# A cross network's Gram product, cut into two half-height matmuls in two PSUM banks

### What is the reference?

```python
e = jnp.stack([tbl_f[ids[:, f]] for f in range(39)], axis=1)      # 512 x 39 x 16
x0 = xk = e
for W in (f0, f1, f2):                       # 39*39, 128*39, 128*39 rows, 128 columns
    z = jnp.einsum('bfd,bgd->bfgd', x0, xk).reshape(b, f * g, d)
    xk = jnp.einsum('bpd,pm->bmd', z, W)
    outs.append(xk)
z = jnp.sum(jnp.concatenate(outs, axis=1), axis=-1)               # 512 x 384
h = jnp.maximum(jnp.concatenate([z, dense_ctx], axis=1) @ W_top1 + b_top1, 0.0)
h = jnp.maximum(h @ W_top2 + b_top2, 0.0)
y = h @ W_top3
```

### What was edited?

The Gram product of a tile becomes two matmuls: partitions 0 to 63 (samples 0 to 3 of the tile) and 64 to 127 (samples 4 to 7), each 160 columns wide, the first into psg as before, the second into the last 160 columns of the bank pst. The spread scalars are 4 samples wide instead of 8, as both halves use the same columns. Since pst is now shared, the four turned tiles lie 39 columns apart instead of 117, TensorE waits for the last copy of pst before it turns, and for the scalar copies before it writes a Gram product. ScalarE copies the Gram product in two pieces. The tables that place work in the block are different in some entries, and the MLP at the end uses other banks.

```diff
--- before.py
+++ after.py
@@ -39,6 +39,7 @@
 TB = BB // TILES
 SHIFTS = (F + 1) // 2
 SPT = 3
+HB = TB // 2
 L0T = -(-SHIFTS // SPT)
 ROWS = SPT * F
 FPC = 4
@@ -58,7 +59,7 @@
 assert all(p.count("a") == SLOTS and p.count("d") <= SLOTS for p in PATTERN)
 
 
-L0_AT = {(0, 6): [0], (0, 8): [1], (1, 2): [2], (1, 3): [3], (1, 7): [4], (2, 1): [5], (2, 3): [6]}
+L0_AT = {(0, 6): [0], (0, 7): [1], (1, 0): [2], (1, 6): [3], (1, 9): [4], (2, 3): [5], (2, 4): [6]}
 L0_AT_FIRST = {(1, 6): [0], (1, 8): [1], (2, 0): [2], (2, 2): [3], (2, 4): [4], (2, 6): [5], (2, 8): [6]}
 TURN_AT = (0, 8)
 TURN_AT_FIRST = (1, 5)
@@ -69,18 +70,18 @@
 L0_END = 6
 NS = len(SPLIT)
 HIGHS, LOWS = 4, 4
-ZH_AT = {(0, 0): 3, (0, 4): 4, (1, 2): 5, (1, 3): 6}
+ZH_AT = {(0, 0): 3, (0, 2): 4, (1, 3): 5, (1, 4): 6}
 ZH_EARLY_AT = {(2, 2): 0, (2, 5): 1, (3, 5): 2}
 assert sorted([*ZH_AT.values(), *ZH_EARLY_AT.values()]) == SPLIT
 
 
 SUM_AT = (2, 0)
 SUM_AT_FIRST = (3, 0)
-HIGH_AT = {(2, 3): 0, (3, 1): 1, (3, 4): 2}
+HIGH_AT = {(2, 2): 0, (3, 0): 1, (3, 4): 2}
 HIGH_AT_FIRST = {(3, 2): 0, (3, 3): 1, (3, 5): 2}
-LOW_AT = {(2, 3): 0, (3, 1): 1, (3, 3): 2}
+LOW_AT = {(2, 2): 0, (3, 1): 1, (3, 3): 2}
 LOW_AT_FIRST = {(3, 1): 0, (3, 2): 1, (3, 3): 2}
-SCALARS_AT = {(2, 3): 0, (3, 1): 1, (3, 2): 2}
+SCALARS_AT = {(1, 0): 0, (2, 0): 1, (3, 3): 2}
 PIECES = [(0, 2), (2, 4), (4, L0T)]
 FIRST_PIECES = [(0, 1), (1, 3), (3, 5), (5, L0T)]
 LAST = BB * (F - FPC * (CH - 1))
@@ -142,7 +143,7 @@
         wt3_sb = sb("wt3_sb", [128, H2T])
         bt1_sb = sb("bt1_sb", [128, H1T])
         bt2_sb = sb("bt2_sb", [128, H2T])
-        mask_sb = sb("mask_sb", [128, TB])
+        mask_sb = sb("mask_sb", [128, HB])
         ident_sb = sb("ident_sb", [128, ROWS])
 
         ids_sb = sb("ids_sb", [128, (NBLK + 1) * CH], I32)
@@ -163,7 +164,7 @@
         parts = sb("parts", [128, 2, SLOTS, GF * M])
         cur1 = sb("cur1", [128, 2, M])
 
-        x0d = sb("x0d", [128, 2, TB, FX])
+        x0d = sb("x0d", [128, 2, HB, FX])
         gram = sb("gram", [128, FX, B])
         s0 = sb("s0", [128, B])
 
@@ -210,6 +211,7 @@
         ps0 = ctx.enter_context(nc.psum_tensor("ps0", [128, 512], F32))
         pst = ctx.enter_context(nc.psum_tensor("pst", [128, 512], F32))
         psg = ctx.enter_context(nc.psum_tensor("psg", [128, 512], F32))
+        psh = pst[:, 512 - HB * FX:512]
 
         ids_in, w0_in, w1_in, const_in, mlp_in, wt2_in, w2a_in, w2b_in = (
             sem(n) for n in ("ids_in", "w0_in", "w1_in", "const_in", "mlp_in", "wt2_in", "w2a_in", "w2b_in"))
@@ -380,8 +382,8 @@
                 if t >= 2 or not starts(b):
                     pool.wait_ge(g2_done, T - 1)
                 pool.tensor_tensor(x0d[:, t % 2, :, :],
-                                   x0c[:, t, :].unsqueeze(1).to_broadcast([128, TB, FX]),
-                                   mask_sb[:, :].unsqueeze(2).to_broadcast([128, TB, FX]),
+                                   x0c[:, t, :].unsqueeze(1).to_broadcast([128, HB, FX]),
+                                   mask_sb[:, :].unsqueeze(2).to_broadcast([128, HB, FX]),
                                    ALU.mult).then_inc(x0d_ready, 1)
 
             def first_block():
@@ -635,12 +637,12 @@
                     act.wait_ge(acc_steps, (b - 1) * ND + D_OFF[t + 1])
                     act.wait_ge(act_prods, (b - 1) * NA + A_OFF[t + 1])
                     act.wait_ge(x0d_ready, (b - 1) * TILES + t + 1)
-                act.activation(x0c[:, t, 0:F], pst[:, ROWS * t:ROWS * t + F], ACT.Copy).then_inc(x0c_ready, 1)
-
-            def gram_out(T, at):
+                act.activation(x0c[:, t, 0:F], pst[:, F * t:F * t + F], ACT.Copy).then_inc(x0c_ready, 1)
+
+            def gram_out(T, first, second):
                 act.wait_ge(g2_done, T + 1)
-                act.activation(gram[:, :, at], psg[:, 0:TB * FX].rearrange("p (b f) -> p f b", f=FX),
-                               ACT.Copy).then_inc(g2_copied, 1)
+                act.activation(gram[:, :, first], psg[:, 0:HB * FX].rearrange("p (b f) -> p f b", f=FX), ACT.Copy)
+                act.activation(gram[:, :, second], psh.rearrange("p (b f) -> p f b", f=FX), ACT.Copy).then_inc(g2_copied, 1)
 
             def block_of(b, ahead, ahead2):
                 for t in range(TILES):
@@ -660,9 +662,7 @@
                                                 scale=x0c[:, t, GF * g + j:GF * g + j + 1])
                         op.then_inc(act_prods, 1)
                         if n == 1 and (t >= 2 or not starts(b)):
-                            at = (slice((T - 2) * TB, (T - 1) * TB) if isinstance(T, int)
-                                  else bass.ds((T - 2) * TB, TB))
-                            gram_out(T - 2, at)
+                            gram_out(T - 2, bass.ds((T - 2) * TB, HB), bass.ds((T - 2) * TB + HB, HB))
                         if ahead and not starts(b) and (t, n) in ZH_AT:
                             pair_high_part(b + 1, ZH_AT[t, n])
                         if ahead2 and (t, n) in ZH_EARLY_AT:
@@ -715,7 +715,7 @@
             act.wait_ge(w2a_in, 16)
             w2_high(0)
             for T in range(NBLK * TILES - 2, NBLK * TILES):
-                gram_out(T, slice(T * TB, (T + 1) * TB))
+                gram_out(T, slice(T * TB, T * TB + HB), slice(T * TB + HB, T * TB + TB))
                 if T == NBLK * TILES - 2:
                     w2_high(1)
 
@@ -732,7 +732,7 @@
             act.activation(s2[:, :], psg[:, :], ACT.Copy).then_inc(s2_ready, 1)
             act.wait_ge(const_in, 16 * 5)
             act.wait_ge(c1_ready, NBLK * TILES)
-            for m, y in enumerate([ps0, pst, psa[0], psa[1]][:H1T]):
+            for m, y in enumerate([ps0, psa[0], psa[1], psa[2]][:H1T]):
                 act.wait_ge(h1_done, m + 1)
                 act.activation(h1[:, m, :], y[:, :], ACT.Relu, bias=bt1_sb[:, m:m + 1]).then_inc(h1_ready, 1)
             for m in range(H2T):
@@ -772,8 +772,10 @@
                     pe.wait_ge(loaded[0], 16 * PIECE_DMAS[0] * b)
                 if not starts(b):
                     pe.wait_ge(x0c_ready, b * TILES)
+                if not isinstance(b, int) or b >= 2:
+                    pe.wait_ge(g2_copied, (b - 1) * TILES - 1)
                 for t in range(TILES):
-                    op = pe.transpose(pst[:, ROWS * t:ROWS * t + ROWS], x0t[0:ROWS, 128 * t:128 * t + 128], ident_sb[0:ROWS, :])
+                    op = pe.transpose(pst[:, F * t:F * t + ROWS], x0t[0:ROWS, 128 * t:128 * t + 128], ident_sb[0:ROWS, :])
                 op.then_inc(tr_done, 1)
 
             def grams(T, t):
@@ -782,8 +784,9 @@
                 pe.wait_ge(x0d_ready, T + 1)
                 if not isinstance(T, int) or T > 0:
                     pe.wait_ge(g2_copied, T)
-                pe.matmul(psg[:, 0:TB * FX], cur1[:, t % 2, :], x0d[:, t % 2, :, :].rearrange("p b f -> p (b f)"),
-                          start=True, stop=True).then_inc(g2_done, 1)
+                rows = x0d[:, t % 2, :, :].rearrange("p b f -> p (b f)")
+                pe.matmul(psg[:, 0:HB * FX], cur1[0:64, t % 2, :], rows[0:64, :], start=True, stop=True)
+                pe.matmul(psh, cur1[64:128, t % 2, :], rows[64:128, :], start=True, stop=True).then_inc(g2_done, 1)
 
             def block_of(b, ahead):
                 for t in range(TILES):
@@ -816,6 +819,11 @@
                             if (t, g) == (TURN_AT_FIRST if starts(b) else TURN_AT):
                                 turn_x0(b + 1)
                         if g == NG - 1 and (t or not starts(b)):
+                            if t == 0:
+                                pe.wait_ge(x0c_ready, T + 4)
+                            elif ahead:
+                                copied = sum(at < (t, SLOTS - 1) for at in SCALARS_AT)
+                                pe.wait_ge(x0c_ready, (b + 1) * TILES + copied)
                             grams(T - 1, (t - 1) % TILES)
 
 
@@ -841,12 +849,13 @@
             pe.wait_ge(mlp_in, 16 * 3)
             pe.wait_ge(s0_summed, NBLK)
             pe.wait_ge(x0c_ready, NBLK * TILES)
-            banks = [ps0, pst, psa[0], psa[1]][:H1T]
+            banks = [ps0, psa[0], psa[1], psa[2]][:H1T]
             for m, y in enumerate(banks):
                 c = slice(128 * m, 128 * m + 128)
+                if m == 1:
+                    pe.wait_ge(act_prods, NBLK * NA)
                 if m == 2:
                     grams(NBLK * TILES - 1, TILES - 1)
-                    pe.wait_ge(act_prods, NBLK * NA)
                 pe.matmul(y[:, :], wt1_sb[:, 0, c], s0[:, :], start=True, stop=False)
                 pe.matmul(y[:, :], wt1_sb[0:16, 3, c], dense_sb, start=False, stop=False)
 
@@ -919,7 +928,7 @@
     def by_tile(rows):
         return np.ascontiguousarray(w0[rows.reshape(-1)].reshape(L0T, ROWS, M).transpose(1, 0, 2))
 
-    samples = np.arange(128)[:, None] // D == np.arange(TB)[None, :]
+    samples = np.arange(128)[:, None] // D % HB == np.arange(HB)[None, :]
     arrays = {
         "tables": np.concatenate(tabs, axis=0),
```

### What did one profiled run look like?

How to read it: one execution, slowest core, us unless ns; L and a number is a source line. 1 busy time by engine, 2 the same in 40 slices (tenths; PEclk the granted TensorE clock), 3 DMA queues, 4 the chain that set the end, 5 groups by cost and what they waited for, 6 DMA issues and landing times.

```text
span 657.3 us, 12150 instructions
## 1 busy us (share of the span) xinstructions
PE 622.4 (95%) x2609; PEld 480.1 (73%) x2609; DVE 537.6 (82%) x1216; ACT 540.2 (82%) x1884; POOL 482.4 (73%) x458
## 2 busy tenths in 40 slices
PE   0599899999999999999999999999999999999898
PEld 0156678888888888888888888888888888875673
DVE  1457688989898989898989889898989898998970
ACT  1246688989898989898989989898989898988772
POOL 6878778889898989898989898898978753002430
PEclk9999999999999999999999999999999999999999
DMA  8552322222313031213131312222230420402000
GB/s 218 118 123 68 72 67 53 54 72 43 81 31 91 12 91 33 75 43 81 42 82 42 82 42 67 57 48 76 40 84 9 101 60 1 115 1 77 1 0 0
DMA packets 58221, 40.29 MB, mean 61 GB/s; under 512 B 36625, under 2 KB 41055, under 8 KB 58202
## 3 DMA queue, kind: packets, MB, share of 16 engines
q1 hardware_dynamic: 52376, 38.73, 23.2%
q0 software_dynamic: 5120, 1.29, 2.2%
q10 hardware_dynamic: 706, 0.06, 0.1%
HBM read 38.13 MB, written 1.94 MB: 61 GB/s over the span
## 4 chain that ended last, share of the span: by engine, by line
PE 85%; POOL 6%; issue 3%; ACT 2%; DVE 2%; DMA 0%; ACTq 0%; DVEq 0%; POOLq 0%
PE psa L807 13%; PE psa L808 13%; PE psa L811 13%; PE psd L807 8%; PE psd L811 8%; PE psd L808 8%; PE psg L785 5%; POOL emb_first L351 4%; PE ps L762 4%; PE ps L760 3%; PE ps L761 3%; ACT parts L659 2%; POOL emb L357 1%; PE psg L872 1%; PE psd L887 1%
## 5 line engine op out<-in xcount | busy, mean ns | idle before, releaser
L659 ACT ACTIVATE parts<-psa,x0c 128x128 f32<-128x128 f32 x1536 | 449.3, 459 | 52.8 <-PE psa L811 48.0
L552 DVE SCALAR_TENSOR_TENSOR parts<-psd,x0c,parts 128x128 f32<-128x128 f32 x960 | 266.3, 345 | 58.2 <-PE psd L811 54.0
L523 DVE TENSOR_REDUCE cur<-parts 128x64 f32<-128x1536 f32 x128 | 223.8, 1749 | 7.7 <-DVE parts L552 3.0
L807 PE MATMUL psa<-w1h,x1h 128*128 128x512 f32 x384 | 168.9, 440 | 1.3 <-ACT parts L659 0.8
L373 POOL TENSOR_TENSOR z0l<-pairs,z0h 117x512 fp32r<-117x512 f32 (+1 forms) x98 | 126.4, 1297 | 45.4 <-ACT z0h L615 44.7
L808 PE MATMUL psa<-w1l,x1h 128*128 128x512 f32 x384 | 151.8, 395 | 0.0
L811 PE MATMUL psa<-w1h,x1l 128*128 128x512 f32 x384 | 151.5, 395 | 0.0
L357 POOL DMA_INDIRECT emb<-tables,idx x130 | 126.7, 974 | 24.3 <-issue 22.1
L366 POOL TENSOR_TENSOR pairs<-x0t,pairs 117x512 f32<-117x512 f32 (+1 forms) x105 | 135.1, 1296 | 5.3 <-DMA x0t<-x_rows 4.5
L807 PE MATMUL psd<-w1h,x1h 128*128 128x512 f32 (+1 forms) x256 | 100.8, 394 | 2.4 <-DVE parts L552 2.4
L811 PE MATMUL psd<-w1h,x1l 128*128 128x512 f32 (+1 forms) x256 | 97.4, 380 | 0.0
(11 more groups left out here) (83 smaller groups left out, 563.0 us busy)
## 6 DMA issues: line engine op xcount, KB each, us to landing
pairs<-x_rows SPq DMA_DIRECT2D x113, 156.0 KB
pairs<-x_rows SPq DMA_DIRECT2D x30, 234.0 KB
x0t<-x_rows SPq DMA_DIRECT2D x16, 234.0 KB
emb<-tables,idx POOLq DMA_INDIRECT x130
x_rows<-emb SPq DMA_DIRECT2D x13, 72.0 KB, 2.2
wt_sb<-w_top SPq DMA_DIRECT2D x1, 768.0 KB, 5.9
parts<-w SPq DMA_DIRECT2D x1, 704.0 KB, 4.8
x_rows<-emb SPq DMA_DIRECT2D x13, 40.0 KB, 1.9
```

What stands on the lines that cost most here:

```text
L523: return dve.tensor_reduce(cur1[:, t % 2, first:end], terms[:, first:end, :, :], AX.XY, ALU.add)
L552: op = dve.scalar_tensor_tensor(acc, y[:, M * j:M * j + M], x0c[:, t, GF * g + j:GF * g + j + 1], acc, ALU.mult, ALU.add)
L659: op = act.activation(lanes(dst, j), y[:, M * j:M * j + M], ACT.Copy, scale=x0c[:, t, GF * g + j:GF * g + j + 1])
L807: pe.matmul(y[:, 0:n], hi, w1h[:, c], start=True, stop=False)
```

### What were the times without the change?

| what | value |
|---|---|
| time, median of 3 runs | 660.7 us (658.04 to 661.42) |
| the profiled execution, its time and its span | 659.08 us, 657.3 us |
| TensorE matmuls busy | 622.4 us, 95% |
| VectorE busy | 537.6 us, 82% |
| ScalarE busy | 540.2 us, 82% |
| GpSimd busy | 482.4 us, 73% |
| granted TensorE clock | 9 (the highest digit) in all 40 slices |
| Gram matmul, 320 columns, mean of one instruction | 432 ns, 128 instructions |
| ScalarE's copy of the Gram products, 128 x 320, one in the loop | 516 ns |
| ScalarE's copy of the x0 scalars, 128 x 39, one in the loop | 322 ns |
| GpSimd's spread, 128 x 320 | 727 ns, 64 instructions |

### What was expected?

TensorE was taken to bound the kernel; 0.13 us a tile, 8.6 us in all, less 2 to 4 us for weight loads and array changes, gave a likeliest time of 655 us, range 647 to 665 us.

### What happened to the run time?

Slower: a run takes 1.1% more time than it did.

The changed kernel takes 665.98 us (median of 10 runs, 665.02 to 672.86) against 660.57 us for the kernel before (median of 10, 658.04 to 662.46). The changed kernel's median lies 1 us above the predicted range. The ratio of after to before is 1.0107, with a 95% interval of 1.0073 to 1.0141: the change makes the kernel slower by about 7 us by the ratio, 5.4 us by the medians. The profiled execution of after took 667.63 us, its span is 665.8 us, 8.5 us more than that of before.

A forecast was written before the change was run, and what follows sets the result against it.

The forecast's parts named there:

- TensorE sets the end: Whole kernel: TensorE makes up 85% of the chain that ended last; a tile's Gram gain or cost moves the end 64 times.
- The price before: Each tile's Gram product before the change: a pair of 320-column matmul instructions occupying about 0.54 us, 0.27 us each.
- Only the second piece of the first half runs beside the first piece of the second half: Gram product after: four pieces of about 0.13 us take three pieces' time, 0.40 us, gaining 0.13 us a tile, 8.6 us.
- The term for loading weights and changing height: At the half-height Gram matmuls: 2 to 4 us taken off the gain for weight loads and half/full array change, an estimate.
- The way to a slower kernel: Around each half-array pair: two exposed 0.12 us waits against 0.13 us won, 7 us, ending at 668 us; slower: chance 0.17.
- ScalarE's second copy and its fuller quarters of a block: ScalarE, per tile: a second short copy, about 0.2 us more, absorbed by the other quarters and three banks of slack.
- GpSimd's spread off the path: GpSimd's spread of scalars for the Gram product: halved, and off the path.

### Why was the prediction wrong?

It forecast 655 us, faster, with a range of 647 to 665 us; the kernel took 666 us, slower by 1.07% (0.73 to 1.41%). The main cause is the change between full-height matmuls (128 rows) and half-height ones (64 rows): each tile's visit to half height saves 0.27 us of streaming and costs 0.40 us around it. With full-height matmuls put back, and every bank, copy, wait and placement of the change kept, the kernel took 661.5 us, 0.32% above the kernel before (0.08 to 0.56%). In the traces the stretch from the first to the last Gram product is 552.8 us in the changed kernel, 545.8 us with full height put back and 545.2 us before. The ratios put 0.75% on the height, 4.9 us, but both intervals are some tenths of a per cent wide; the stretch in the traces, at a granted clock of 1.00 and without the start and the end of the kernel, puts 7.0 us on it.

- **TensorE sets the end, and each tile's Gram product (the 320 columns, once a tile) counts 64 times: right.** The product kept TensorE 0.13 us longer per tile, and the distance from the first to the last one grew by 7.6 us.
- **The price before, 0.54 us a tile: right.** The same two instructions cut into four full-height pieces took 0.55 us.
- **"Only the second piece of the first half runs beside the first piece of the second half": wrong, and on the cautious side.** The compiled order takes the halves in turn, and both pieces of each pair start within 0.01 us. Two pieces of 0.13 us remain of four. With one half left out, the visit still took 0.67 us, so the second half is free. The gain in streaming is the full 0.27 us a tile, 17 us in all. The Trainium skill, "TensorE: Matmul & The Clock Gate", section "Part 3: Packing small matmuls — row/col tiling", says that matmuls in different row groups start about 4 ns apart; the trace agrees, with starts 0.01 us apart at its resolution.
- **The term for loading weights and changing height, 2 to 4 us in all: the step that failed.** That is 0.03 to 0.06 us a tile, and the prediction worked it out from no row. It measured 0.40 us a tile, 26 us in all, more than the 17 us won: about 0.21 us on the way into half height and 0.20 us on the way out. Each way it is about 0.10 us from the end of the streaming ahead until the next weights start to load, and about another 0.10 us until the matmul streams. Before the change those loads ran under the matmul ahead (from 343.69 us, for a Gram product that streams from 343.86). Computing the half-height pair twice cost 16.5 us more, 0.26 us a tile, which is its streaming alone, so the 0.40 us belong to the visit and not to each matmul. The Trainium skill, "TensorEngine Tiling (Array Packing)", section "Key Properties", says that changing the tiling mode drains TensorE. The trace agrees: the first load on either side starts 0.10 us after the matmul ahead has ended its step, and the weight loads are idle for 0.25 us and 0.17 us at the two changes.
- **The way to a slower kernel: right in kind, too small.** The prediction gave as its strongest rival that TensorE runs empty at each change and that the weights can't be loaded ahead, at 0.12 us each way against 0.13 us won, ending at 668 us, with a chance of 0.17 for slower. The real waits are 0.20 us each against 0.27 us won. Both of its sizes were off by about 0.15 us a tile, in opposite directions, so it was luck that its time came near the measured one; its mechanism is the one that the traces show.
- **ScalarE's second copy and its fuller quarters of a block: absorbed, right.** The two copies take 0.32 and 0.33 us (medians) where one took 0.52 us. TensorE waited for ScalarE's scaled results 1.2 us in the whole kernel, 0.8 us before. The new placements alone gave 661.05 against 659.37 us, a ratio with 1 inside its interval. All of the change but the height is 0.6 us between the first and the last Gram product, and at most 3.7 us by the times.
- **GpSimd's spread off the path: right.** It fell from 727 to 459 ns, less than by half. With it back at 320 columns, beside full-height matmuls, the kernel was faster than the changed one, so nothing hung on it.

The price could have been read before the change. The kernel before already puts 16-row matmuls between 128-row ones in its last stage. Its TensorE timeline there:

```profile
605.09 1.12 PE L851 MATMUL psa<-x0t,wt_sb 16*128 16x512 f32 x2
606.14 1.12 PE L850 MATMUL psa<-s,wt_sb 128*128 128x512 f32 x2
607.19 1.12 PE L851 MATMUL psa<-x0t,wt_sb 16*128 16x512 f32 x2
608.24 0.50 PE L866 MATMUL psg<-w1h 128*128 128x512 f32 x1
```

Each pair of instructions takes a step of 1.05 us. By the 0.27 us that one of the Gram product's instructions of 320 columns takes, one of 512 columns takes 0.43 us and the pair 0.85 us (an estimate, in proportion to the columns). The other 0.20 us at every change of height is the number that the prediction lacked. The weight loads of the same stretch, also of before, show its mark: each first load starts together with its matmul, where in the dense stream it starts 0.17 us ahead (343.69 for 343.86), and has idle time before it:

```profile
605.08 0.29 PEld L851 LDWEIGHTS psa<-x0t,wt_sb 16*128 16x128 f32 x2 [0.76 <-issue]
606.13 0.30 PEld L850 LDWEIGHTS psa<-s,wt_sb 128*128 128x128 f32 x2 [0.76 <-issue]
607.19 0.29 PEld L851 LDWEIGHTS psa<-x0t,wt_sb 16*128 16x128 f32 x2 [0.76 <-issue]
```

What stays open: how the 0.20 us of one change divide between emptying the array and loading the first weights was only read from the starts of the loads, not isolated; and where the 2 us (0.5 to 3.7) that stay with full height come from. Between the first and the last Gram product there are only 0.6 us in the traces, so the rest, if it is there, lies before or after the tiles, where the times of the traces also differ by the granted clock: with full height put back it was 0.91 in the first 60 us and 0.97 after 600 us, in the kernel before 1.00 in both.

### What carries over to other kernels?

Two half-height matmuls side by side halve the streaming, but each visit to half height costs about 0.40 us of TensorE in a dense full-height stream; a visit pays only if it saves more than that. With the half-height pair computed twice in one visit, the visit took 0.95 us, while two full-height products take 2 x 0.54 us. By this estimate two tiles' products in one visit would save 0.13 us for both, about 4 us in the kernel; no run grouped them, and one product a visit loses. Before pricing such a change, look in the trace for places where heights already alternate, and compare the distance between starts with the streaming time. The mark to look for is a weight load that starts together with its matmul and not ahead of it, with idle time before it, in a stretch where TensorE itself shows none.

### What did the runs show of the hardware?

- A change between 128-row and 64-row matmuls, at the full granted clock, keeps TensorE from streaming for 0.20 to 0.21 us each way. A change between 16 and 128 rows in the last stage cost the same, about 0.20 us by the estimate above.
- Matmuls of 117 rows between ones of 128 paid nothing: in the loop of the kernel before, starts from one to the other are 0.23 to 0.24 us apart, as within one height. Its TensorE timeline:

```profile
330.44 0.40 PE L811 MATMUL psd<-w1h,x1l 128*128 128x512 f32 x1
330.68 0.40 PE L760 MATMUL ps<-z0h,w0h 117*128 117x512 f32 x1
...
331.15 0.40 PE L762 MATMUL ps<-z0h,w0l 117*128 117x512 f32 x1
331.38 0.40 PE L807 MATMUL psa<-w1h,x1h 128*128 128x512 f32 x1
```

- Two half-height matmuls on different rows, written one after the other, run side by side: their pieces start within 0.01 us of each other, and a visit with one half left out took the same 0.67 us.
- The page's busy time hides the loss. TensorE is shown busy for all of 100 to 500 us in before and after, since a matmul's modelled duration covers the gap (the one ahead of the first half-height matmul runs from 338.70 to 339.04, and the next starts at 338.97); only the distances between starts and the queue of weight loads show it.
